# Router logits through four column groups of TensorE, with the ranks of a strip placed behind the next strip's message

### What does this kernel compute?

```python
def gnn(H, A, W):
    d = jnp.sum(A, axis=1) ** (-0.5)
    return jax.nn.relu((d[:, None] * A * d[None, :]) @ H @ W)

def ffn(xf, router_w, router_b, W1, b1, W2, b2):
    logits = xf @ router_w.T + router_b          # 8192 x 32
    idx = jnp.argmax(logits, axis=-1)
    h = jax.nn.relu(jnp.einsum('nd,ndh->nh', xf, W1[idx]) + b1[idx])
    return jax.nn.relu(jnp.einsum('nh,nhd->nd', h, W2[idx]) + b2[idx])

x = x + gnn(layernorm(x), adj, W)
x = x + ffn(layernorm(x), ...)
```

### What was edited?

The route step becomes two. In the first, the router's weights (128 x 32) are the stationary operand, loaded for each of the four blocks of a strip into another group of 32 columns, and the turned rows (128 x 128) are streamed; the result is logits with experts on partitions. ScalarE copies it to SBUF, and a step later, one 128 x 128 turn on TensorE brings the rows back onto partitions for VectorE. The rank and mark steps of a strip move from 7 and 11 steps behind its message to 8 and 13 steps, which is behind the next strip's message and behind its route; for the strip sorted last they come at 8 and 11. The steps behind it, groups of tiles among them, move by one. In the list at the end, the logits of the last strip stand behind the other strip's last quarter of experts.

```diff
@@ -138,36 +138,43 @@
 
     at = -8
     for n in range(NR):
-        at = max(ready[n], at + 8)
+        last, at = at, max(ready[n], at + 8)
         step(at, "message", n)
+        if n > 0:
+            step(last + 8, "rank", n - 1)
         step(at + 4, "flip", n)
         step(at + 5, "route", n)
-        step(at + 7, "rank", n)
-        step(at + (11 if n < NR - 1 else 10), "mark", n)
-    PLACED = at + 10
+        if n > 0:
+            step(last + 13, "mark", n - 1)
+        step(at + 6, "logits", n)
+    step(at + 8, "rank", NR - 1)
+    step(at + 11, "mark", NR - 1)
+    PLACED = at + 11
     FIRST_GROUP = PLACED + 8
     for n in range(NR, STRIPS - 2):
         at = max(ready[n], PLACED + 1)
         step(at, "message", n)
         step(at + 4, "flip", n)
         step(at + 5, "route", n)
-        step(at + 7, "choose", n)
+        step(at + 6, "logits", n)
+        step(at + 8, "choose", n)
         for c in range(QUARTERS):
-            step(at + 8, "experts", n, c)
-        step(at + 9, "emit", n)
-        FIRST_GROUP = max(FIRST_GROUP, at + 10)
+            step(at + 9, "experts", n, c)
+        step(at + 10, "emit", n)
+        FIRST_GROUP = max(FIRST_GROUP, at + 11)
     for k in range(GROUPS + 2):
         step(min(end - 1, FIRST_GROUP + k), "group", k)
     m, n = STRIPS - 2, STRIPS - 1
     at = max(ready[m], FIRST_GROUP) + 1
-    assert at + 7 < end
+    assert at + 8 < end
     step(at, "message", m)
     step(at + 4, "flip", m)
     step(at + 5, "route", m)
-    step(at + 7, "choose", m)
+    step(at + 6, "logits", m)
+    step(at + 8, "choose", m)
     steps_at.setdefault(end, []).extend([
         ("experts", m, 0), ("message", n), ("experts", m, 1), ("flip", n), ("experts", m, 2),
-        ("route", n), ("experts", m, 3), ("choose", n), ("emit", m)])
+        ("route", n), ("experts", m, 3), ("logits", n), ("choose", n), ("emit", m)])
     for c in range(QUARTERS):
         steps_at[end] += [("experts", n, c)]
     steps_at[end] += [("emit", n)]
...
@@ -630,6 +640,10 @@
                 act.wait_ge(f_y_turned, n + 1)
                 nc.scalar.activation(y_t[n % 2], pm[:, :], ACT.Copy).then_inc(f_y_t, 1)
 
+            def logits(n):
+                act.wait_ge(f_scores, n + 1)
+                nc.scalar.activation(scores, pm[:, 0:P], ACT.Copy).then_inc(f_scores_kept, 1)
+
             def choose(n):
                 act.wait_ge(f_hot_turned, n - NR + 1)
                 nc.scalar.activation(hot_t[n % 2], pm[0:3 * E, :], ACT.Copy).then_inc(f_hot, 1)
...
@@ -782,7 +798,7 @@
                     dve.wait_ge(experts_set, 4 + EC)
                     dve.wait_ge(sort_set, 11)
                 dve.wait_ge(f_logits, n + 1)
-                chain(nc.vector.tensor_tensor(logit[:, :, :], pm[:, 0:B * E].rearrange("p (b e) -> p b e", b=B),
+                chain(nc.vector.tensor_tensor(logit[:, :, :], pm[:, P:P + B * E].rearrange("p (b e) -> p b e", b=B),
                                               rb[:, :].unsqueeze(1).broadcast_to((P, B, E)), ALU.add))
                 chain(nc.vector.tensor_reduce(best[:, :], logit[:, :, :], AX.X, ALU.max))
                 chain(nc.vector.tensor_tensor(hit[:, :, :], logit[:, :, :], wide(best[:, :]), ALU.is_equal))
...
@@ -963,6 +979,8 @@
             def message(n):
                 s = ffn[n]
                 pe.wait_ge(prod_saved, saved_2.get(s, STRIPS))
+                if n > 0:
+                    pe.wait_ge(f_onehot, n)
                 if n > NR:
                     pe.wait_ge(f_which, n - NR)
                 for b in range(B):
...
@@ -980,9 +998,13 @@
             def route(n):
                 pe.wait_ge(f_y_t, n + 1)
                 for b in range(B):
-                    ins = nc.tensor.matmul(pm[:, b * E:b * E + E], y_t[n % 2][:, b * P:b * P + P], rw_t[:, :],
+                    ins = nc.tensor.matmul(pm[E * b:E * b + E, 0:P], rw_t[:, :], y_t[n % 2][:, b * P:b * P + P],
                                            start=True, stop=True)
-                ins.then_inc(f_logits, 1)
+                ins.then_inc(f_scores, 1)
+
+            def logits(n):
+                pe.wait_ge(f_scores_kept, n + 1)
+                nc.tensor.transpose(pm[:, P:P + B * E], scores, ident[:, :]).then_inc(f_logits, 1)
 
             def choose(n):
                 pe.wait_ge(f_onehot, n + 1)
```

More of the change, by code:

```diff
@@ L317, in gnn_ffn_kernel @@
         out_row = room2(GROUPS * TG).bitcast(U32)
+        scores = room2(P)
         def bank(name, count):
@@ L361, in gnn_ffn_kernel @@
         f_y_t = sem("f_y_t")
+        f_scores = sem("f_scores")
+        f_scores_kept = sem("f_scores_kept")
         f_logits = sem("f_logits")
@@ L678, in _ @@
                         flip(*n)
+                    elif what == "logits":
+                        logits(*n)
                     elif what == "choose":
@@ L890, in _ @@
                         message(*n)
-                    elif what == "route":
+                    elif what == "logits":
                         route(*n)
```

### What did one profiled run look like?

The page is one execution under the profiler, slowest core; times in us unless marked ns, Lnnn a source line. Parts: engine busy times, 40 slices in busy tenths (PEclk is TensorE's granted clock), DMA queues, the critical chain, the costliest instruction groups (busy, mean ns, idle before and its releaser), DMA issues.

```text
span 1181.4 us, 14909 instructions
## 1 busy us (share of the span) xinstructions
PE 1043.9 (88%) x4660; PEld 775.7 (66%) x4660; DVE 738.7 (63%) x1412; ACT 680.3 (58%) x2208; POOL 201.7 (17%) x312
## 2 busy tenths in 40 slices
PE   0224578899999999999999999999999999998988
PEld 0123467688888888888888888864555454444556
DVE  4666677767778686866768675536665665323444
ACT  5878888888889687876778676611111110022333
POOL 1000000000000000001101010023322332127774
PEclk9967869999999999999999999999999999998989
DMA  9999999999999988989999989678889888899930
GB/s 376 429 427 428 427 407 412 402 414 397 418 396 384 389 334 342 364 311 370 344 389 355 367 321 336 234 251 304 285 302 304 303 290 299 285 348 340 342 124 19
DMA packets 76944, 400.70 MB, mean 339 GB/s; under 512 B 10140, under 2 KB 32894, under 8 KB 60480
## 3 DMA queue, kind: packets, MB, share of 16 engines
q1 hardware_dynamic: 53280, 355.93, 78.6%
q0 software_dynamic: 11616, 32.13, 8.1%
q10 hardware_dynamic: 11968, 11.68, 3.1%
HBM read 376.55 MB, written 25.24 MB: 340 GB/s over the span
## 4 chain that ended last, share of the span: by engine, by line
PE 66%; DMA 16%; ACT 11%; DVE 3%; issue 2%; SPq 0%; POOL 0%; ACTq 0%; POOLq 0%; DVEq 0%
PE bank L923 39%; PE bank L938 19%; DMA raw<-in_adj 12%; ACT discard L595 10%; DMA prod<-sorted_rows 3%; PE bank L969 1%; PE bank L983 1%; PE banks_two L1066 1%; PE bank L1082 1%; DMA raw<-in_pack 1%; PE banks_two L1050 1%; PE bank L1038 1%; PE bank L977 1%; ACT root L582 1%; DVE turned L722 1%
## 5 line engine op out<-in xcount | busy, mean ns | idle before, releaser
L595 ACT ACTIVATE discard<-raw 128x512 bf16<-128x512 f32 x920 | 564.9, 616 | 56.3 <-DMA raw<-in_adj 55.4
L923 PE MATMUL bank<-turned,g 128*128 128x256 f32 x2120 | 485.9, 385 | 9.1 <-DVE turned L722 8.8
L923 PEld LDWEIGHTS bank<-turned,g 128*128 128x128 f32 x2120 | 407.3, 193 | 66.8 <-DVE turned L722 10.4
L722 DVE STREAM_TRANSPOSE turned<-raw 128x1024 f32<-128x1024 f32 x265 | 308.2, 1210 | 54.9 <-DMA raw<-in_adj 53.3
L938 PE MATMUL bank<-turned,g 128*128 128x512 f32 x608 | 286.2, 609 | 0.8 <-ACT prod L577 0.8
L938 PEld LDWEIGHTS bank<-turned,g 128*128 128x128 f32 x608 | 109.6, 193 | 107.2 <-issue 104.4
L595 ACT ACTIVATION_READ_ACCUMULATOR discard<-raw 128x1 f32 x920 | 172.6, 188 | 0.0
L479 POOL TENSOR_TENSOR pairs<-part 128x16 f32<-128x16 f32 x32 | 6.7, 208 | 672.9 <-ACT discard L595 672.9
L923 PE MATMUL bank<-prod,g 128*128 128x256 f32 x464 | 115.1, 393 | 4.2 <-DVE prod L722 4.2
L923 PEld LDWEIGHTS bank<-prod,g 128*128 128x128 f32 x464 | 91.0, 198 | 18.7 <-DVE prod L722 5.8
L553 POOL DMA_INDIRECT out<-raw,turned x88 | 87.6, 996 | 46.2 <-issue 25.7
(11 more groups left out here) (132 smaller groups left out, 656.6 us busy)
## 6 DMA issues: line engine op xcount, KB each, us to landing
raw<-in_adj SPq DMA_DIRECT2D x128, 2048.0 KB, 10.3
turned<-in_adj_t SPq DMA_DIRECT2D x152, 512.0 KB, 4.9
sorted_rows<-no_row POOLq DMA_DIRECT2D x22, 514.0 KB, 14.5
prod<-sorted_rows ACTq DMA_DIRECT2D x22, 514.0 KB, 8.1
xs<-in_x POOLq DMA_DIRECT2D x32, 256.0 KB, 6.9
raw<-in_pack SPq DMA_DIRECT2D x88, 80.5 KB
out<-raw,turned POOLq DMA_INDIRECT x88
turned<-in_L_ffn_W POOLq DMA_DIRECT2D x2, 512.0 KB, 7.9
```

Source lines behind the costliest of these rows:

```text
L595: nc.scalar.activation(discard[:, k % 2, :], raw[:, n % RAW, i, :], ACT.Copy, accum_out=part[:, s % 2, u, i, q:q + 1])\
L722: nc.vector.transpose(dst, src[:, :, :, p[2] % TQ, :]).then_inc(piece_turned, 1)
L923: ins = nc.tensor.matmul(bank[:, HROWS * u:HROWS * u + HROWS], g[:, t, b, :], slot(p)[:, b, :], start=(b == groups[0] and i in opens), sto ...
```

### How long did it take before?

| | |
|---|---|
| time, median of 3 runs | 1181.41 us (1179.26 to 1184.11) |
| profiled execution: its time, its span | 1183.15 us, 1181.4 us |
| TensorE, matrix multiplications, busy | 1043.9 us (88% of the span) |
| VectorE busy / ScalarE busy | 738.7 us / 680.3 us |
| 850 to 1011 us: TensorE busy, ScalarE busy | 160.16 us, 17.17 us |
| 1140 to 1181.4 us: TensorE busy | 36.21 us |
| waits of TensorE from 690 to 850 us that the trace names | one, 0.8 us |
| one strip, message to next message (930.59 to 947.34) | 16.75 us |
| VectorE's residual add and norm for one message (1147.99 to 1151.70) | 3.71 us |
| ScalarE's four instructions on one message (L624) | 1.14 us |
| one piece (four L938 instructions) behind a flip | 1.72 us |

### What did the forecast say?

The prediction took TensorE to set the pace where the change acts. Route savings of 3 us against 2.4 us for the last strip's choice and 0.5 us for a tile group summed close to zero: 1182 us, range 1177.5 to 1187.

### What happened to the run time?

Run time stayed within half a per cent, up by 0.19%.

The changed kernel took 1184.16 us (median of 20 runs, 1181.98 to 1187.85), the kernel before, timed beside it, 1181.82 us. The ratio is 1.0019, 95% interval 1.0010 to 1.0027: 2.3 us slower, inside the forecast range and inside half a per cent.

A forecast was written before the change was run, and what follows sets the result against it.

The forecast's parts named there:

- the forecast range: Whole kernel: 1177.5 to 1187 us; chance 0.81 within 0.5%, 0.07 faster, 0.12 slower.
- The route gets cheaper by 0.14 to 0.25 us a strip, 2 to 4 us in all: Router work on TensorE: old route 0.81 us, new 0.45 to 0.56 plus a 0.11 us turn, over 15 strips.
- Mark may come to TensorE before VectorE has finished the ranks: Mark in the strips: 0.5 us wait in each of 13 would cancel the gain, bringing 1188 us; slower had 0.12.
- VectorE's choice of the last strip hides behind nothing and puts 2.4 us on the path: At the end: choose must wait for VectorE's 2.17 us chain and the hops, about 2.4 us more.
- One more tile group without a piece beside it costs 0.5 us: At the end: groups begin one step later, so one more runs without a piece beside it, about 0.5 us.
- ScalarE's time costs nothing unless TensorE has to wait for it: Where the change acts: VectorE or ScalarE time costs nothing unless TensorE waits for it.
- TensorE alone sets the end: Second part: TensorE sets the pace, busy 160.16 of 161 us; every microsecond off its router work shortens it.
- The central forecast, 1182: Whole kernel: 1182 us, from a sum of -3 + 2.4 + 0.5, close to zero.

### Why was the prediction right, and which of its terms was too small?

The main cause: the kernel became 2.3 us slower because the last strip lost more than the other strips gained. In the changed kernel, TensorE waits 2.3 us for VectorE's choice of that strip and then runs at half its clock for 6.7 us; from the other strip's second pair of hidden products to the start of VectorE's last instruction this is 39.23 us against 34.35. The thirteen strips in front take 229.86 us against 232.58. That is 4.9 lost and 2.7 gained, each read from one profiled execution. With the last strip alone put back to the old form, the stretch was 34.36 us again, and the kernel ran at 0.9993 of the kernel before (0.9980 to 1.0005).

- **The route gets cheaper by 0.14 to 0.25 us a strip, 2 to 4 us in all.** Right in the sum, and in part by luck. Route took 0.35 us and not the 0.45 to 0.56 that were put for it; with the added turn of 0.11 us the work shrank by 0.35 us a strip, from 0.81. That is about 4.5 us over the 13 strips by these rows. Waits that the sum held at nothing (the next point) took a part of it back, and 2.7 us were gained. The price came from the nearest row, an expert product in two column positions (0.56 us for eight instructions, where eight of full width take 0.89); four positions overlap further. The Trainium skill, "TensorEngine Tiling (Array Packing)", section "Theoretical Speedup", gives up to four times for a dimension of 32. The trace agrees with the direction, with 0.89 to 0.35, about 2.5 times.
- **Mark may come to TensorE before VectorE has finished the ranks.** This was named as the strongest way to slower, with 0.5 us a strip. It happened, with 0.17 us in 11 strips, 1.8 us: the two sides, both estimated at 10.7 us, were indeed that close. With mark one step later these waits went, and the sorted strips took 0.96 us less.
- **VectorE's choice of the last strip hides behind nothing and puts 2.4 us on the path.** Right in mechanism; this is the term that was too small. The wait measured 2.3 us, but the prediction's price ended with the wait. Behind it the granted clock was 0.50, and six expert instructions took 5.14 us and not 2.96. With the wait filled by products that nobody reads, the clock stayed at 1.00, the six took 2.96 us, and the stretch was 36.57 us: the term is 4.9 us, 2.2 for the wait and 2.7 for the clock. The Trainium skill, "TensorE: Matmul & The Clock Gate", section "What's actually happening", says that the half rate is the default and that activity releases it; the trace agrees, with 0.50 behind the empty stretch and 1.00 where the same stretch was full.
- **One more tile group without a piece beside it costs 0.5 us.** The group is there: in the changed kernel's trace no piece stands between 1126.84 and 1137.66 us, where the kernel before has one at 1130.93. Its price is not shown. The stretch with the groups took 127.3 to 133.0 us in three profiles with the old order and 129.5 to 133.4 in five with the new; half a microsecond can't be read from that.
- **ScalarE's time costs nothing unless TensorE has to wait for it.** Right as a rule, but the sum held no such wait. There is one: for the logits of the late strip that is worked among the tile groups, TensorE waited 1.6 us for ScalarE's copy, in all five profiles with the new route. It lies in the same stretch, and what it cost in time is not shown.
- **TensorE alone sets the end.** The sum was made on one path, and this was incomplete. GpSimd scatters the sorted results 88 times at 1.29 us (0.98 busy, 0.30 between), some 115 us from the first result on. In six of eight profiles the kernel ended 3.1 to 3.2 us behind the start of VectorE's last instruction; in the other two (last strip put back, and wait filled) it ended later, and both times 7.5 us behind the end of the last scatter (1175.0 to 1182.5 and 1171.8 to 1179.3). With 12 scatters left out, the kernel before ran at 0.9987 of its time (0.9976 to 0.9999). So a gain at TensorE's end can be cut off after a few microseconds. This fits that putting the last strip back gave 3.1 us, with an uncertainty of 1.8, and not 4.9, and that 12 scatters fewer then took it to 0.9971.

The central forecast, 1182, was 2.2 us below the measured time, and the missing clock term is 2.7 us. It came so near with luck as well: the route saved more than forecast, and the waits that the sum left out took a part of it back. What stays open: the stage differences don't add up to the time everywhere. The kernel before with the last route moved behind the experts lost 5.9 us in its last stretch and 3.2 us (1.7 to 4.6) in time; the scatters can make the loss smaller, since they hold up the kernel before as well, but this is argued and not measured.

### What carries over to other kernels?

A change that lengthens a dependent chain in exchange for engine time should be made where other work covers the chain, and left out for the piece worked last, where nothing covers it. Price a new wait of TensorE with what follows it: here a 2.3 us wait cost 4.9 in its stretch, as the next instructions ran at half clock. And before a gain at the end of the critical path is counted in full, look for the second-latest chain: here GpSimd's, which by the 7.5 us was 1.2 to 4.4 us behind in the four profiles with all scatters that it did not end.

### What did the runs show of the hardware that was not expected?

- A gap of 2.26 us in TensorE's work was followed by a granted clock of 0.50 from 1160.2 to 1166.9 us, although the engine had been busy up to the gap at 1.00; filled, the clock stayed at 1.00. The clock dropped in the same place in all three traced kernels that had the gap (the next six expert instructions in 5.14, 5.42 and 5.42 us) and in none of the five that hadn't it (2.96 us).
- Eight instructions of 128 streamed columns took 0.89 us at full width, 0.56 us in two column positions and 0.35 us in four groups of 32.
- One indirect scatter of 128 rows by GpSimd took 1.29 us from start to start, the same with TensorE's clock at 0.50 and at 1.00, and 88 of them are a chain of their own of some 115 us.
